# Dropping the smallest fifth of each attention row: rounds of eight on DVE in place of a bitwise threshold search

**Profiler page.** How to read it: one execution, slowest core, us unless ns; L and a number is a source line. 1 busy time by engine, 2 the same in 40 slices (tenths; PEclk the granted TensorE clock), 3 DMA queues, 4 the chain that set the end, 5 groups by cost and what they waited for, 6 DMA issues and landing times.

```text
span 2274.2 us, 26630 instructions
## 1 busy us (share of the span) xinstructions
PE 2013.3 (89%) x8486; PEld 1611.6 (71%) x8486; DVE 1558.0 (69%) x3126; ACT 1411.9 (62%) x2911; POOL 1425.4 (63%) x1060
## 2 busy tenths in 40 slices
PE   0202999998999989998999989999999999999998
PEld 0101778876887778876887778877788778878886
DVE  6556776878769776778669776788768665673333
ACT  0586578736885478735885478835886388832221
POOL 0100566776677666776677766676677777776765
PEclk9755999999999999999999999999999999999999
DMA  9333578765785668756776668765785556555554
GB/s 371 150 111 120 222 258 303 273 225 219 291 306 213 254 249 299 290 214 230 284 290 241 241 239 298 292 225 222 279 303 195 191 193 222 213 198 211 216 217 153
DMA packets 131803, 541.51 MB, mean 238 GB/s; under 512 B 15184, under 2 KB 15696, under 8 KB 115280
## 3 DMA queue, kind: packets, MB, share of 16 engines
q1 hardware_dynamic: 131664, 539.82, 63.8%
HBM read 405.54 MB, written 134.22 MB: 237 GB/s over the span
## 4 chain that ended last, share of the span: by engine, by line
PE 63%; DVE 23%; ACT 7%; issue 4%; DMA 2%; SPq 0%; POOL 0%; POOLq 0%; DVEq 0%
PE ps_y L299 15%; PE ps_y L300 15%; PE ps_y L301 15%; ACT junk L403 5%; PE ps_out L325 4%; PE ps_out L328 4%; PE ps_out L327 4%; PE ps_out L326 4%; DVE xs L538 3%; DVE o_sb L652 3%; DVE y_lo L646 2%; DVE work L564 2%; DVE work L565 2%; DVE work L601 1%; DVE prob L561 1%
## 5 line engine op out<-in xcount | busy, mean ns | idle before, releaser
L497 POOL TENSOR_TENSOR o_sb<-o_sb,x_nat 128x512 f32<-128x512 f32 x512 | 686.3, 1361 | 619.5 <-DVE o_sb L652 619.5
L491 POOL TENSOR_TENSOR xt_lo<-xt_in,xt_hi 128x512 fp32r<-128x512 f32 x512 | 708.8, 1405 | 186.0 <-ACT xt_hi L451 185.7
L299 PE MATMUL ps_y<-adj_hi,xt_hi 128*128 128x512 f32 x2048 | 819.5, 400 | 4.8 <-DVE adj_lo L606 4.8
L300 PE MATMUL ps_y<-adj_lo,xt_hi 128*128 128x512 f32 x2048 | 803.4, 392 | 0.0
L301 PE MATMUL ps_y<-adj_hi,xt_lo 128*128 128x512 f32 x2048 | 801.7, 391 | 0.0
L403 ACT ACTIVATE junk<-prob,cand 128x512 bf16<-128x512 f32 x928 | 659.5, 714 | 31.0 <-DVE cand L583 31.0
L646 DVE TENSOR_TENSOR y_lo<-ps_y,y_hi 128x1024 fp32r<-128x1024 f32 x256 | 312.3, 1220 | 359.4 <-ACT y_hi L457 359.4
L457 ACT CAST y_hi<-ps_y 128x1024 fp32r<-128x1024 f32 x256 | 258.8, 1011 | 426.4 <-PE ps_y L301 426.4
L299 PEld LDWEIGHTS ps_y<-adj_hi,xt_hi 128*128 128x128 f32 x2048 | 389.2, 190 | 97.2 <-issue 8.2
L300 PEld LDWEIGHTS ps_y<-adj_lo,xt_hi 128*128 128x128 f32 x2048 | 388.5, 190 | 89.9 <-issue 8.1
L301 PEld LDWEIGHTS ps_y<-adj_hi,xt_lo 128*128 128x128 f32 x2048 | 387.4, 189 | 83.4
(11 more groups left out here) (80 smaller groups left out, 1427.3 us busy)
## 6 DMA issues: line engine op xcount, KB each, us to landing
stage<-x_time_dram SPq DMA_DIRECT2D x128, 1024.0 KB, 7.5
xt_in<-xt_dram SPq DMA_DIRECT2D x256, 512.0 KB, 3.6
x_nat<-x_dram SPq DMA_DIRECT2D x256, 512.0 KB, 4.5
out_dram<-o_sb SPq DMA_DIRECT2D x256, 512.0 KB, 3.0
cw_sb<-cw_dram SPq DMA_DIRECT2D x1, 1024.0 KB, 7.8
cwa_sb<-cwa_dram SPq DMA_DIRECT2D x1, 1024.0 KB, 10.8
memT_sb<-mem_t_dram SPq DMA_DIRECT2D x1, 256.0 KB, 7.5
emb_sb<-emb_dram SPq DMA_DIRECT2D x1, 256.0 KB, 5.4
```

What stands on the lines that cost most here:

```text
L299: nc.tensor.matmul(o, xt_hi[:, g % XS, s, i, :], hi, start=i == 0, stop=False)
L300: nc.tensor.matmul(o, xt_hi[:, g % XS, s, i, :], lo, start=False, stop=False)
L491: nc.gpsimd.tensor_tensor(xt_lo[:, g % XS, s, :, :], xt_in[:, g % XT, s, :, :], xt_hi[:, g % XS, s, :, :], ALU.subtract).then_inc(xl_ready, 1)
L497: nc.gpsimd.tensor_tensor(o_sb[:, g % OB, s, :], o_sb[:, g % OB, s, :], x_nat[:, g % XN, s, :], ALU.add).then_inc(row_done, 1)
```

**Starting point.**

| | before |
|---|---|
| median of 3 runs | 2276.93 us (2276.43 to 2277.13) |
| profiled execution, own time | 2275.98 us |
| profiled execution, span | 2274.2 us |
| busy PE / DVE / ACT / POOL | 2013.3 / 1558.0 / 1411.9 / 1425.4 us |
| mean granted PE clock | 0.952 of full speed |
| chain that ended last, PE / DVE / ACT | 63% / 23% / 7% |

**Computes.**

```python
# B, C, N, T = 8, 128, 512, 64
xw = einsum('bcnt,dc->bdnt', x, W_w) + W_b
h = transpose(xw, (0, 3, 2, 1)).sum(axis=1)          # sum over the 64 times
e = h @ a_vec[:c] + transpose(h @ a_vec[c:])
adj1 = softmax(relu(h @ memory.T * scale))
adj2 = softmax(relu(h @ h.T * scale))
adj_w = softmax(e * cw + (stack([adj1, adj2], -1) @ fc_w[0] + fc_b[0]) * cwa)
_, idx = top_k(adj_w, 409)                           # int(512 * 0.8) of each row
adj = adj_w * mask(idx)                              # the other 103 become 0
xh = einsum('bcnt,bnm->bcmt', xw, adj)
xh = einsum('bcnt,cd->bdnt', xh, theta)
out = (einsum('bcnt,dc->bdnt', xh, conv_w) + conv_b) * emb + x
```

**Change tried.** The values are kept negated (the mixing matrix `mixT` is negated too, which cancels it), so that the 103 smallest are the largest. DVE finds eight of them with `max` and overwrites them with -2 by `match_replace`, in 13 rounds for each tile; in the last round one of the eight is replaced by the mark. What is still above the mark is kept. The tiles run in two groups of two. The nodes are reversed on the host, so that among equal values those of the higher index are marked first. The chunks of batch 1 are loaded from the layout of `x` and multiplied by W and summed over time on PE, into `ps_out`, ahead of the first step; the other batches are summed by DVE as before.

```diff
-BITS = 30
+DROP = N - KEEP
+ROUNDS = (DROP + 7) // 8
+MARK = -2.0
-MAKE = [3, 5, 8, 11]
-SEARCH = [11, 13, 16, 18]
-MASK = [51, 53, 56, 58]
+MAKE = [1, 3, 22, 25]
+SEARCH = [11, 11, 34, 34]
+MASK = [33, 34, 56, 57]
-    return [n for n in range(BITS) if SEARCH[i] + 4 * n // 3 == u]
+    return [(i, n) for i in range(NT) for n in range(ROUNDS) if SEARCH[i] + 5 * n // 3 == u]
...
+            def fold_time(j):
+                c = CHUNKS + j
+                pe.wait_ge(staged[c % STAGE], 16 * (c // STAGE + 1))
+                slots = stage_slots(c).rearrange("p q (k n) -> p (q k) n", n=N)
+                for k in range(4):
+                    last = nc.tensor.matmul(ps_out[:, 0, :], wT_sb[:, :], slots[:, k, :], start=j == 0 and k == 0, stop=j == CHUNKS - 1 and k == 3)
+                last.then_inc(folded, 1)
...
-                    if u == PROJECT_H:
+                    if r == 1:
+                        for j in refills_at(u):
+                            fold_time(j)
+                    elif u == PROJECT_H:
                         project_h(r)
...
-            nc.scalar.copy(mixT[:, :], ps_adj[:, 0, 0:P]).then_inc(pre_sb, 1)
+            nc.scalar.mul(mixT[:, :], ps_adj[:, 0, 0:P], -1.0).then_inc(pre_sb, 1)
...
-                    for i in range(NT):
-                        for n in bits_at(i, u):
-                            count_tile(a, i, n)
                     for i in at(MASK, u, 1):
-                        compare(a, i)
-                    for i in at(MASK, u, 4):
                         high_adj(a, i)
...
-                V.reciprocal(lrec[:, i:i + 1], lsum[:, i:i + 1]).then_inc(lrec_ready, 1)
+                after(step(V.reciprocal(rec[:, i:i + 1], lsum[:, i:i + 1])))
+                V.tensor_scalar(lrec[:, i:i + 1], rec[:, i:i + 1], -1.0, None, ALU.mult).then_inc(lrec_ready, 1)
...
+            def smallest(a, i, n):
+                if n == 0:
+                    dve.wait_ge(prob_ready, a * NT + i + 1)
+                    values = prob[:, i, :]
+                else:
+                    after(replaced[a, i, n - 1])
+                    values = rest[:, i, :]
+                found = step(V.max(low8[:, i, :], values))
+                if n == ROUNDS - 1:
+                    after(found)
+                    found = step(V.memset(low8[:, i, DROP - 8 * n:8], MARK))
+                return found
+
+            def mark(a, i, n, found):
+                after(found)
+                values = prob[:, i, :] if n == 0 else rest[:, i, :]
+                replaced[a, i, n] = step(V.match_replace(rest[:, i, :], low8[:, i, :], values, MARK))
...
             def apply_mask(a, i):
-                p, w = prob[:, i, :], work[:, i % WB, 0, :]
-                after(steps[0])
-                after(step(V.scalar_tensor_tensor(w, sgn[:, i % 2, :], BIG, w, ALU.mult, ALU.add)))
-                V.scalar_tensor_tensor(p, w, ties_neg[:, i:i + 1], p, ALU.is_ge, ALU.mult).then_inc(masked, 1)
+                after(replaced[a, i, ROUNDS - 1])
+                V.scalar_tensor_tensor(prob[:, i, :], rest[:, i, :], MARK, prob[:, i, :], ALU.is_gt, ALU.mult).then_inc(masked, 1)
...
-                    tiles = [(i, n) for i in range(NT) for n in bits_at(i, u)]
-                    for i, n in tiles:
-                        judge(a, i, n)
-                    for i, n in tiles:
-                        move_cand(a, i, n)
+                    found = [(i, n, smallest(a, i, n)) for i, n in rounds_at(u)]
+                    for i, n, step_of_max in found:
+                        mark(a, i, n, step_of_max)
...
                     for j in chunks_at(u):
-                        add_time(r, j)
+                        if r != 1:
+                            add_time(r, j)
```

More of the change, by code:

```diff
@@ L8 @@
 F32R = mybir.dt.float32r
-BF16 = mybir.dt.bfloat16
-I32 = mybir.dt.int32
 ALU = mybir.AluOpType
@@ L32, with rounds_at @@
 STAGE = 3
-BITS = 30
-ENOUGH = 2 * KEEP - 1 - N
-FIRST_CAND = -2 ** 31 + 2 ** (BITS - 1)
-BIG = 2.0 * N
+DROP = N - KEEP
+ROUNDS = (DROP + 7) // 8
+MARK = -2.0
 Q = 32
-MAKE = [3, 5, 8, 11]
-SEARCH = [11, 13, 16, 18]
-MASK = [51, 53, 56, 58]
+MAKE = [1, 3, 22, 25]
+SEARCH = [11, 11, 34, 34]
+MASK = [33, 34, 56, 57]
 PROJECT_H, PROJECT_WH = 55, 57
-def bits_at(i, u):
-    return [n for n in range(BITS) if SEARCH[i] + 4 * n // 3 == u]
+def rounds_at(u):
+    return [(i, n) for i in range(NT) for n in range(ROUNDS) if SEARCH[i] + 5 * n // 3 == u]
 def chunks_at(u):
@@ L56, in refills_at, with build @@
     return [j for j in range(CHUNKS) if 7 * j // 2 + 3 == u]
-def build(nc, x, xt, x_time, w_nat, w_t, w_b, theta_t, conv_t, conv_b, mem_t, a_vec, cw, cwa, fc, emb, cand0, out):
+def build(nc, x, xt, x_time, w_nat, w_t, w_b, theta_t, conv_t, conv_b, mem_t, a_vec, cw, cwa, fc, emb, out):
     with ExitStack() as ctx:
@@ L82, in build @@
         work = sb("work", [P, WB, 2, N])
-        sgn = sb("sgn", [P, 2, N])
-        junk = sb("junk", [P, NT, N], BF16)
+        rest = sb("rest", [P, NT, N])
         cw_sb = sb("cw_sb", [P, NT, N])
@@ L105, in build @@
         fc_sb = sb("fc_sb", [P, 3])
[L106 to L113, removed]
+        low8 = sb("low8", [P, NT, 8])
         sneg = sb("sneg", [P, NT, 2])
@@ L120, in build @@
         wh1 = sb("wh1", [P, NT])
-        one = sb("one", [P, 1])
+        rec = sb("rec", [P, NT])
         ps_y = [ps(f"ps_y{i}", [P, 2, N]) for i in range(YB)]
@@ L148, in build @@
         h_ps = sem("h_ps")
+        folded = sem("folded")
         h_sb = sem("h_sb")
@@ L164, in build @@
         prob_ready = sem("prob_ready")
[L165 to L170, removed]
         masked = sem("masked")
@@ L174, in build, with stage_slots, sums_done @@
         dve_step = sem("dve_step")
-        N_WEIGHTS, N_TABLES = 16 * 10, 16 * 3
+        N_WEIGHTS, N_TABLES = 16 * 9, 16 * 3
+        def stage_slots(c):
+            return stage[:, c % STAGE, :, :].rearrange("p n t -> p (n t)").rearrange("p (q f) -> p q f", f=2 * N)
+        def sums_done(r):
+            return CHUNKS * (r + 1 if r == 0 else r)
         def at(start, u, offset):
@@ L192, in load_chunk @@
                     return
[L193 to L196, removed]
+                before, r, j = c - STAGE, c // CHUNKS, c % CHUNKS
+                if 0 <= before < CHUNKS:
+                    sp.wait_ge(summed, before + 1)
+                elif CHUNKS <= before < 2 * CHUNKS:
+                    sp.wait_ge(folded, before - CHUNKS + 1)
+                elif before >= 2 * CHUNKS:
+                    sp.wait_ge(summed, before - CHUNKS + 1)
+                if r == 1:
+                    sp.dma_start(stage_slots(c), x[1, 2 * j:2 * j + 2].rearrange("q c k n -> c q (k n)")).then_inc(staged[c % STAGE], 16)
+                else:
+                    sp.dma_start(stage[:, c % STAGE, :, :], x_time[r, :, j * CN:(j + 1) * CN, :]).then_inc(staged[c % STAGE], 16)
             def load_xt(g):
@@ L216, in _ @@
             for dst, src in ((w_sb, w_nat), (wT_sb, w_t), (thT_sb, theta_t), (cvT_sb, conv_t), (memT_sb, mem_t),
-                             (wb_sb, w_b), (cb_sb, conv_b), (a_sb, a_vec), (cand0_sb, cand0)):
+                             (wb_sb, w_b), (cb_sb, conv_b), (a_sb, a_vec)):
                 sp.dma_start(dst[:, :], src).then_inc(weights_in, 16)
@@ L255, in project_h @@
             def project_h(r):
-                pe.wait_ge(summed, CHUNKS * (r + 1))
+                pe.wait_ge(summed, sums_done(r))
                 pe.wait_ge(relu_done, r * NT)
                 nc.tensor.matmul(ps_adj[:, 0, :], wT_sb[:, :], xs[:, :], start=True, stop=True).then_inc(h_ps, 1)
+            def fold_time(j):
[5 more added lines that the diff above has]
+                last.then_inc(folded, 1)
             def project_wh(r):
@@ L363, in take_h @@
             def take_h(r):
-                act.wait_ge(h_ps, r + 1)
-                nc.scalar.activation(hT[:, :], ps_adj[:, 0, :], ACT.Identity, bias=wb_t[:, 0:1]).then_inc(h_sb, 1)
+                if r == 1:
+                    act.wait_ge(folded, CHUNKS)
+                    h = ps_out[:, 0, :]
+                else:
+                    act.wait_ge(h_ps, 1 if r == 0 else r)
+                    h = ps_adj[:, 0, :]
+                nc.scalar.activation(hT[:, :], h, ACT.Identity, bias=wb_t[:, 0:1]).then_inc(h_sb, 1)
             def take_e(r):
@@ L394, in normalise @@
                 nc.scalar.mul(prob[:, i, :], prob[:, i, :], lrec[:, i:i + 1]).then_inc(prob_ready, 1)
[L396 to L409, removed]
             def high_adj(a, i):
@@ L529, in after @@
                 dve.wait_ge(dve_step, n)
-            after(step(V.memset(one[:, :], 1.0)))
             def add_time(r, j):
@@ L535, in add_time @@
                 dve.wait_ge(staged[c % STAGE], 16 * (c // STAGE + 1))
-                if j == 0 and r > 0:
-                    dve.wait_ge(h_ps, r)
+                if j == 0 and r > 1:
+                    dve.wait_ge(h_ps, r - 1)
```

(32 more changed lines are left out.)

**Outcome.** Change in run time: -3.8%.

| | before | after |
|---|---|---|
| median | 2276.68 us (2275.02 to 2277.13) | 2191.06 us (2189.56 to 2191.66) |
| ratio | | 0.9624, 95% interval 0.9608 to 0.9641 |
| span of the profiled execution | 2274.2 us | 2189.6 us |
| mean granted PE clock | 0.952 | 0.984 |

A forecast was written before the change was run, and what follows sets the result against it. A 157 us chain of tile making, ACT and DVE search turns and time sums bounds the start, then PE sets the pace. About 45 us saved there plus 0 to 2 us a batch gives 2225 us, range 2175 to 2275.

The forecast's parts named there:

- 112 us against 157: Start, first scores to last tile: rounds 70 us, tile making 20 and 14, masks 8, against the old 157; about 45 saved.
- A round of finding and replacing: DVE's search: two passes over 128x512 at 0.68 us each, 1.35 us a round, 52 rounds, 70 us in all.
- Making two tiles ahead of the search: Start: DVE needs five passes, some 7 us a tile; two tiles before the search take 20 us with ACT's part.
- The making within the search and the masks: Start, on DVE: two tiles made during the search take 14 us, and the masks add 8.
- the sixteen reductions, 36 us, and ACT's turns: Start: the change takes sixteen reductions of 2.27 us, 36 us, from DVE, and the ACT turns with them.
- the sums, multiplied and added up on PE: Start: folds of 64 matmuls on PE, 1.04 us each, take 67 us beside the search and should be hidden.
- The batches were forecast to gain 0 to 2 us each: Later batches: DVE loses 18 us of judgings, their moves and 31 of waiting, gains 70; gain 0 to 2 a batch.
- much relieved, splits earlier: Later batches: ACT, much relieved, splits earlier; no size of its own, within the gain of 0 to 2 us a batch.
- making the third and fourth tile in the search overflows DVE: Later batches: DVE nearly fills a pair's 7.3 us in the search; making tiles three and four overflows by some 10 us.
- at the change of batches: Old kernel's later batches: PE loses 5.7 us of 32 there, clock 0.89; about equal to the new overflow.
- The rival, a replacing pass of twice the estimate: A round costs 2 us, 104 a batch; DVE bounds the search, the kernel ends near 2440 us; slower 0.11.

**Why the prediction was right, and which term was mis-sized.**

The main cause of the faster time is the start, before the first node matmul. There the bitwise search ran as a loop of two engines, ACT counting (busy 58 of 67 us in the search) and DVE judging beside the second batch's time sums (37 of 67 us); the change took the counts off ACT and the sums off DVE at once. Measured by DVE's first split of the column sums, which follows the first steps, the start became 61.4 us shorter (171.1 us against 232.5), of 84.6 us in all. Neither part does this alone: with only the sums moved to PE the start gave 6.0 us, with only the new search 26.1 us, with both 61.4. The other 29.3 us come from the two together. With the old search ACT is busy with the counts for 59 of 67 us when DVE is relieved, and they make up 83 us of the chain where they had been 64; with the new search and the sums beside it DVE is busy for 40.6 of 41 us, and the sums cost their full 35 us.

The predicted 2225 us was 34 us too high. The measured 2191.06 us lies in the range of 2175 to 2275, and the mechanism stands: a shorter start, and batches that change little.

- The start was forecast at 45 us saved and gave 61.4. The step that was mis-sized is "112 us against 157", the time from the first scores to the last tile. Of the 112 us, 99 were measured (63.4 to 162.6 us). A round of finding and replacing was put at 1.35 us and takes 1.25, because successive passes overlap a little (behind two finding passes of 0.68 us each the next pass starts after 1.19 us): 65 us, not 70. Making two tiles ahead of the search took 19 us, not 20. The making within the search and the masks were put at 22 us, and 15 are left for them: passes with two inputs were priced by their time in the batches (1.76 us for the longest), and in the start that pass takes 0.75 us. The last 4 us are the way to the first column sums, which the sum left out: 8.5 us from the end of the last tile, where it had been 12.4 us from the old kernel's last ranking scan.
- The forecast took the sixteen reductions, 36 us, and ACT's turns away together and gave neither a price of its own in the start. With the sums put back on DVE beside the new search the start grew by 35.3 us, so there they leave it in full; beside the old search, where they alone were moved, they gave 6.0. The credit belongs to the pair.
- The forecast said that the sums, multiplied and added up on PE, would take 67 us and be hidden. They are: they run from 70.1 to 128.7 us, and PE then waits 28.7 us for the last tiles. But the row of 2.08 us from which 1.04 us for each of the 64 matmuls was read shows one matmul in two parts (the 64 left 128 rows in the trace). By that row they would take 133 us and end behind the last tile, so that the number came out near was luck: one behind the other they took 0.92 us each.
- The batches were forecast to gain 0 to 2 us each and gained 3.3. The step that ACT, "much relieved, splits earlier" was under-sized: with the 120 sign passes of each batch put back on ACT, awaited by nobody, the kernel took 2212.99 us, 21.9 more, and in its profiled execution seven batches took 17.9 of the 23.4 us back. How much is the split itself was not measured alone. The 1.5 to 5.5 us that stay are within the 5.7 us by which the executions of that run differ; if they are real, they may be DVE's waits for the counts or the places where tiles are made, and no run tells these apart.
- That making the third and fourth tile in the search overflows DVE is right: with only 2 of the 13 rounds of a tile run in the later batches (15 values of a row dropped there and not 103) a batch took 6.0 us less, and PE's wait for the scaling fell from 33.2 to 4.5 us over the whole span. The forecast set this against 5.7 us that PE lost "at the change of batches". It misread where: those 32 us lie 49 to 81 us behind the column sums of their batch, where the old kernel too was still making a tile beside the search; at the change itself PE waited 2.7 us. Not foreseen was the wait of the first scores for the column sums, 2.1 us a batch.
- The rival, a replacing pass of twice the estimate, did not happen: 676 ns, beside 680 ns for the finding pass.

**What to carry to other kernels.**

Where two engines work in a loop and both are busy, an item on the chain of waits need not be worth its share: the time sums on DVE were 28 us of the chain and gave 6, since ACT's counts stood close behind. Ask what the second longest way is, and relieve both in one change. Price a pass by rows from the stretch in which it will run, not by its mean elsewhere (0.75 us in the start and 1.76 in the batches for one here). Where PE sets the pace, work taken off an engine for which PE is never seen to wait can still pay: 120 passes on ACT that nobody waited for cost 2.6 us of 254.5 in each batch.

**What the runs showed of the hardware.**

In this kernel a DVE pass that reads two tensors takes very different times with and without POOL beside it, and one that reads a single tensor does not. In the kernel after, DVE's groups of the start, 63 to 162 us, where POOL is nearly idle:

```profile
L587 DVE MATCH_REPLACE8 rest<-low,rest 128x512 f32<-128x512 f32 x48 | 32.1, 679 | 0.0
...
L557 DVE SCALAR_TENSOR_TENSOR work<-work,coef 128x512 f32<-128x512 f32 x4 | 3.0, 746 | 0.2 <-ACT work L401 0.2
```

In the batches the second takes 1778 ns and the first 676 as ever. The timeline of the kernel after in a middle batch (start us, us, engine, line), DVE:

```profile
776.46 1.78 DVE L557 SCALAR_TENSOR_TENSOR work<-work,coef 128x512 f32<-128x512 f32 x1
778.27 0.69 DVE L558 TENSOR_TENSOR work<-work,cwa_sb 128x512 f32<-128x512 f32 x1
...
784.65 0.68 DVE L587 MATCH_REPLACE8 rest<-low,rest 128x512 f32<-128x512 f32 x1
...
795.37 1.67 DVE L558 TENSOR_TENSOR work<-work,cwa_sb 128x512 f32<-128x512 f32 x1
```

and POOL:

```profile
775.94 1.75 POOL L486 TENSOR_TENSOR xt_lo<-xt_in,xt_hi 128x512 fp32r<-128x512 f32 x1
783.63 2.55 POOL L492 TENSOR_TENSOR o_sb<-o_sb,x_nat 128x512 f32<-128x512 f32 x2 [5.94 <-DVE o_sb L636]
...
793.12 3.37 POOL L492 TENSOR_TENSOR o_sb<-o_sb,x_nat 128x512 f32<-128x512 f32 x2 [3.18 <-DVE o_sb L636]
```

The pass at 776.46 us ends 0.55 us after the POOL pass that began before it; the next one, with POOL idle, takes 0.69 us, and the same pass of another tile, at 795.37 us beside POOL, 1.67; the replacing pass runs at 784.65 us right through two POOL passes and takes 0.68. So the rounds of eight, with one 128x512 tensor read in each pass, suit a DVE that shares its time with POOL. The Trainium skill, page SBUF — State Buffer, section "SBUF: two separate sides", states that a DVE operation with two SBUF inputs and a GpSimd operation that reads SBUF take the shared port pair in turn, whichever starts first holding it to its end. The trace agrees, with 1.67 us beside POOL and 0.69 us without it for the same pass; POOL's spans are too rough to check the moment at which one follows the other.
